# Graph attention on one core: two turns for tiles in each step, one on either side of a list, weights one turn later, and the end reordered

## What was changed

A step now has two turns for tiles. `tile_turns` gives every tile a turn h: turn 2k stands at the start of step k, ahead of the list, and turn 2k + 1 behind the list, ahead of `take_top`. In a turn VectorE first makes the weights of the tiles of the turn before, then the logits of its own. Shortlists and lists move from the end of a step to the beginning of the next. TensorE weighs the tiles of an odd turn after the second chunk of the next step, and those of an even turn after the last chunk of their own step. At the end the list of the last unit comes first, then the tiles that are left, and `check_all` moves behind them; `check_last` moves behind the last `finish`.

```diff
-INDEX_LAG = 2.3
-ROWS_LAG = -0.6
-SUMS_LAG = 2.05
+TURNS = 2
+INDEX_LAG = 2.45
+LANDING = 0.2
+TURN_AT = (0.4, 1.05)
+SUMS_AT = (1.45, 2.0)
...
+def tile_turns(units):
+
+    turns, summed, free = [], [], FIRST_GATHER
     for u in units:
         for t in range(u.tile0, u.tile0 + u.n):
             free = max(free, u.final + INDEX_LAG, summed[t - RING] if t >= RING else 0.0) + GATHER_STEPS
-            step = math.ceil(free + ROWS_LAG)
+            turn = TURNS * (math.floor(free) - 1)
+            while turn // TURNS + TURN_AT[turn % TURNS] < free + LANDING:
+                turn += 1
             if t >= 2:
-                step = max(step, steps[t - 2] + 1)
-            if u.final == STEPS - 1 or step >= STEPS:
-                step = max(step, STEPS, steps[t - 1] + 1)
-            steps.append(step)
-            summed.append(step + SUMS_LAG)
-    return steps
+                turn = max(turn, turns[t - 2] + 2, turns[t - 1])
+            summed.append(turn // TURNS + SUMS_AT[turn % TURNS])
+            if turn >= TURNS * STEPS:
+                turn = max(turn, turns[t - 1] + 1)
+            turns.append(turn)
+    return turns
...
+    def weighed(k):
+
+        return tiles(2 * k - 1) + tiles(2 * k)
...
@@ ScalarE, in step k, after the signs of chunk c
-                    if c == 0:
-                        exponents_of(k - 1)
+                    if c == 1:
+                        exponents_of(2 * k)
                     if c == (2 if k < STEPS - 1 else 3):
-                        normalise_of(k - 2)
...
+                        for t in weighed(k - 1):
+                            normalise(t)
+                    if c == CHUNKS - 1:
+                        exponents_of(2 * k + 1)
...
@@ TensorE, in step k
                     if c == 1:
-                        for t in tiles(k - 1):
+                        for t in tiles(2 * k - 1):
                             weigh(t)
                 if k - 1 in number:
                     turn_slots(number[k - 1])
...
+                for t in tiles(2 * k):
+                    weigh(t)
...
             merge(len(units) - 1)
+            for t in tiles(TURNS * STEPS - 1):
+                weigh(t)
             turn_slots(len(units) - 1)
...
+            for t in late:
+                weigh(t)
...
@@ VectorE
+            def turn(h):
+
+                for t in tiles(h - 1):
+                    make_weights(t, t + 1, 0, PAIRS)
+                for t in tiles(h):
                     make_logits(t, t + 1, 0, PAIRS)
...
             for k in range(STEPS):
-                u, ends = unit_of_step[k], k == STEPS - 1
-                logits_of(k)
+                turn(2 * k)
...
+                if k > 0 and ((k - 1 - unit_of_step[k - 1].first) % 2 == 1 or unit_of_step[k - 1].n == 1):
+                    shortlist(k - 1, unit_of_step[k - 1], listing)
+                if k - 1 in number:
+                    list_unit(number[k - 1], listing)
...
+                finish_of(k - 2)
+                invert_of(k - 1)
+                turn(2 * k + 1)
...
+                    take_top(k, unit_of_step[k])
...
                     place_unit(number[k - 1], listing)
...
-                if not ends:
-                    finish_of(k - 2)
-                    invert_of(k - 1)
...
-                if (k - u.first) % 2 == 1 or u.n == 1:
-                    shortlist(k, u, listing)
-                if not ends:
-                    weights_of(k)
-                if k in number:
-                    list_unit(number[k], listing)
...
+            shortlist(STEPS - 1, units[-1], listing)
+            for t in tiles(TURNS * STEPS - 1):
+                make_weights(t, t + 1, 0, PAIRS)
+            list_unit(number[STEPS - 1], listing)
+            finish_of(STEPS - 2)
+            invert_of(STEPS - 1)
             place_unit(number[STEPS - 1], listing)
-            finish_of(STEPS - 3)
-            invert_of(STEPS - 2)
-            weights_of(STEPS - 1)
-            for k in range(STEPS, last_step):
-                logits_of(k)
-                finish_of(k - 2)
-                invert_of(k - 1)
-                weights_of(k)
-            finish_of(last_step - 2)
-            invert_of(last_step - 1)
-            check_all(setup)
+            before = tiles(TURNS * STEPS - 1)
+            finish_of(STEPS - 1)
+            for t in before:
+                invert(t)
+            for t in late[:-1]:
+                make_logits(t, t + 1, 0, PAIRS)
+                make_weights(t, t + 1, 0, PAIRS)
+                for of in before:
+                    finish(of)
+                if t > late[0]:
+                    invert(t - 1)
+                before = [t - 1] if t > late[0] else []
             for n, lo, hi in portions(last_tile):
                 make_logits(last_tile, n, lo, hi)
                 make_weights(last_tile, n, lo, hi)
                 if lo == 0:
-                    finish_of(last_step - 1)
+                    for of in before:
+                        finish(of)
+                    invert(last_tile - 1)
+            finish(last_tile - 1)
+            check_all(setup)
             invert(last_tile)
+            finish(last_tile)
             check_last(setup)
-            finish(last_tile)
```

More of the change, by code:

```diff
@@ L59 @@
 HEAD = BATCHES // CHUNKS
+TURNS = 2
+FIRST_GATHER = 9.0
 GATHER_STEPS = 0.85
-INDEX_LAG = 2.3
-ROWS_LAG = -0.6
-SUMS_LAG = 2.05
+INDEX_LAG = 2.45
+LANDING = 0.2
+TURN_AT = (0.4, 1.05)
+SUMS_AT = (1.45, 2.0)
 PORTIONS = ((0, 4), (4, 6), (6, 8))
@@ L95, in all_units @@
     return units
-def tile_steps(units):
-    steps, summed, free = [], [], 0.0
+def tile_turns(units):
+    turns, summed, free = [], [], FIRST_GATHER
     for u in units:
@@ L140, in gat_kernel, with tiles @@
     number = {u.final: i for i, u in enumerate(units)}
-    step_of = tile_steps(units)
+    turn_of = tile_turns(units)
     tiles_at = {}
[L143 to L148, removed]
+    for t, h in enumerate(turn_of):
+        tiles_at.setdefault(h, []).append(t)
+    last_tile = TILES - 1
+    late = [t for t, h in enumerate(turn_of) if h >= TURNS * STEPS]
+    octets_at = {turn_of[t] // TURNS: t // OCTET for t in range(OCTET, TILES, OCTET)}
+    def tiles(h):
+        return tiles_at.get(h, [])
+    def weighed(k):
+        return tiles(2 * k - 1) + tiles(2 * k)
     def shortlists_of(u):
@@ L569, in _, with exponents_of @@
             rectify(0)
-            def exponents_of(k):
-                for t in tiles(k):
+            def exponents_of(h):
+                for t in tiles(h):
                     exponents(t, t + 1, 0, PAIRS)
-            def normalise_of(k):
-                for t in tiles(k):
-                    normalise(t)
             for k in range(STEPS):
@@ L582, in _ @@
                         rectify_beside(k * CHUNKS + c)
-                    if c == 0:
-                        exponents_of(k - 1)
+                    if c == 1:
+                        exponents_of(2 * k)
                     if c == (2 if k < STEPS - 1 else 3):
-                        normalise_of(k - 2)
-            for k in range(STEPS, last_step + 1):
-                exponents_of(k - 1)
-                normalise_of(k - 2)
+                        for t in weighed(k - 1):
+                            normalise(t)
+                    if c == CHUNKS - 1:
+                        exponents_of(2 * k + 1)
+            for t in weighed(STEPS - 1) + tiles(TURNS * STEPS - 1):
+                normalise(t)
+            for t in late[:-1]:
+                exponents(t, t + 1, 0, PAIRS)
+                if t > late[0]:
+                    normalise(t - 1)
             for n, lo, hi in portions(last_tile):
@@ L728, in _ @@
                     turn_slots(number[k - 1])
-                for t in tiles(k + 1):
-                    if t % OCTET == 0 and t > 0:
-                        spread_s1(t // OCTET)
+                for t in tiles(2 * k):
+                    weigh(t)
+                if k + 2 in octets_at:
+                    spread_s1(octets_at[k + 2])
             merge(len(units) - 1)
+            for t in tiles(TURNS * STEPS - 1):
+                weigh(t)
             turn_slots(len(units) - 1)
-            for k in range(STEPS - 1, last_step + 1):
-                for t in tiles(k):
-                    weigh(t)
+            for t in late:
+                weigh(t)
             pe.wait_ge(flag_ready, 1)
@@ L1015, in check_last, with finish_of @@
                 nc.vector.tensor_tensor(checks[:, 0:1], checks[:, 5:6], checks[:, 6:7], ALU.max).then_inc(checks_ready, 1)
-            def logits_of(k):
-                for t in tiles(k):
+            def turn(h):
+                for t in tiles(h - 1):
+                    make_weights(t, t + 1, 0, PAIRS)
+                for t in tiles(h):
                     make_logits(t, t + 1, 0, PAIRS)
-            def weights_of(k):
-                for t in tiles(k):
-                    make_weights(t, t + 1, 0, PAIRS)
+            def finish_of(k):
```

(65 more changed lines are left out.)

## The computation

```python
h = jnp.maximum(_layernorm(x, axis=-1), 0.0)
g = h @ W1 + b1
e = leaky_relu((g @ a1)[:, None] + (g @ a2)[None, :] + b2, 0.2)
attention = softmax(jnp.where(adj > 0, e, -1e12), axis=1)
out = x + elu(attention @ g)
```

## Where the time went without the edit

| what | before |
|---|---|
| median of 3 runs | 905.42 us (905.01 to 906.88) |
| the profiled execution: its time, its span | 906.28 us, 904.4 us |
| busy, share of the span: TensorE, VectorE, ScalarE, GpSimd | 69%, 61%, 66%, 62% |
| DMA, whole span | 337.15 MB, mean 373 GB/s |
| DMA in the last two fortieths of the span | 58 and 50 GB/s |
| mean granted TensorE clock | 0.816 of full speed |

### One profiled run, no edit

How to read it: one execution, slowest core, us unless ns; L and a number is a source line. 1 busy time by engine, 2 the same in 40 slices (tenths; PEclk the granted TensorE clock), 3 DMA queues, 4 the chain that set the end, 5 groups by cost and what they waited for, 6 DMA issues and landing times.

```text
span 904.4 us, 10522 instructions
## 1 busy us (share of the span) xinstructions
PE 623.8 (69%) x2690; PEld 392.5 (43%) x2728; DVE 548.4 (61%) x2490; ACT 598.4 (66%) x500; POOL 558.6 (62%) x570
## 2 busy tenths in 40 slices
PE   1888885474867667766786867767676676857475
PEld 1565662142544444543553434434443344524254
DVE  8888677453374746465465655474736665586833
ACT  2666567776767686777677777777777767777121
POOL 3222211677777777777757675747576677775642
PEclk9999998676878887877879786877868788787686
DMA  7999999999999999999999999999999999999821
GB/s 301 374 394 395 407 379 403 406 399 396 385 382 402 398 399 401 392 399 401 387 377 401 401 400 404 400 399 400 401 400 399 383 393 399 387 395 374 293 58 50
DMA packets 76734, 337.15 MB, mean 373 GB/s; under 512 B 15590, under 2 KB 29994, under 8 KB 43904
## 3 DMA queue, kind: packets, MB, share of 16 engines
q1 hardware_dynamic: 47664, 279.07, 78.5%
q0 software_dynamic: 29008, 57.39, 17.7%
HBM read 344.85 MB, written 16.81 MB: 400 GB/s over the span
## 4 chain that ended last, share of the span: by engine, by line
PE 30%; DMA 29%; DVE 25%; issue 7%; ACT 5%; POOL 4%; SPq 0%; POOLq 0%; DVEq 0%; ACTq 0%
DMA adj_sb<-adj 24%; PE ps L695 20%; DVE winners L838 7%; PE ps L654 5%; DMA x_sb<-x 4%; ACT signs L529 4%; POOL gathered L512 4%; DVE remaining L848 3%; PE ps L624 3%; DVE shortlists L845 2%; DVE exp_out L941 1%; DVE stats L749 1%; DVE x_sb L944 1%; DMA gathered<-table,index 1%; DVE slots L845 1%
## 5 line engine op out<-in xcount | busy, mean ns | idle before, releaser
L512 POOL DMA_INDIRECT gathered<-table,index x512 | 517.6, 1011 | 214.9 <-issue 153.6
L529 ACT ACTIVATE signs<-adj_sb,below 128x2048 bf16<-128x2048 int32 x256 | 508.7, 1999 | 137.4 <-DMA adj_sb<-adj 111.3
L695 PE MATMUL ps<-gathered,weights 128*128 128x258 f32 x1024 | 332.5, 496 | 87.7 <-DVE weights L925 77.3
L695 PEld LDWEIGHTS ps<-gathered,weights 128*128 128x128 f32 x1024 | 257.1, 257 | 174.7 <-issue 98.0
L838 DVE MAX8 winners<-ps 128x8 f32<-128x128 f32 x512 | 107.1, 281 | 202.2 <-PE ps L654 202.0
L654 PE MATMUL ps<-signs,scaled 128*64 128x512 bf16 (+2 forms) x1016 | 176.6, 416 | 74.0 <-ACT signs L529 73.4
L654 PEld LDWEIGHTS ps<-signs,scaled 128*64 128x64 bf16 (+2 forms) x1024 | 53.8, 109 | 157.9 <-ACT signs L529 102.2
L498 POOL DMA_DIRECT2D table<-gathered x32 | 22.8, 714 | 96.3 <-DVE s_cols L781 96.3
L624 PE MATMUL ps<-w_ext,gathered 128*128 128x258 f32 x256 | 63.3, 390 | 11.1 <-DVE s_cols L781 10.5
L555 ACT ACTIVATE exps<-logits,zero_col 128x64 f32<-128x64 f32 (+1 forms) x66 | 22.0, 338 | 63.5 <-DVE logits L909 63.4
L563 ACT ACTIVATE relu_out<-ps,recip 128x256 f32<-128x256 f32 x64 | 29.6, 463 | 45.5 <-DVE recip L936 45.3
(11 more groups left out here) (99 smaller groups left out, 441.1 us busy)
## 6 DMA issues: line engine op xcount, KB each, us to landing
adj_sb<-adj SPq DMA_DIRECT2D x256, 1024.0 KB, 13.1
table<-gathered POOLq DMA_DIRECT2D x32, 257.0 KB, 11.1
gathered<-table,index POOLq DMA_INDIRECT x512, 2.7
out<-x_sb SPq DMA_DIRECT2D x7, 1024.0 KB, 11.6
x_sb<-x POOLq DMA_DIRECT2D x13, 512.0 KB, 13.8
x_sb<-x SPq DMA_DIRECT2D x3, 512.0 KB, 8.1
out<-x_sb SPq DMA_DIRECT2D x1, 512.0 KB, 3.4
w_ext<-L_gnn_W SPq DMA_DIRECT2D x1, 256.0 KB, 3.7
```

Of the source, the lines that this page charges most:

```text
L512: pool.indirect_dma_start(out=gathered[:, t % RING, q, 0:ROW], out_offset=None, in_=table, in_offset=bass.IndirectOffsetOnAxis(ap=index[:, ...
L529: nc.scalar.activation(signs[:, n % SIGN_RING, :, :], adj_sb[:, n % ADJ_RING, :, :], ACT.Sign, bias=below[:, :]).then_inc(signs_done, 1)
L695: last = nc.tensor.matmul(out_ps[q], weights[:, q, i, :], gathered[:, t % RING, i, :], start=(i == 0), stop=(i == PAIRS - 1))
```

## A guess before measuring

The prediction took full DMA engines to bound the middle and GpSimd's wait and gathers the end. Terms 1 + 11.7 + 3 and a few tenths, about 15.5 us off 905.4, gave 890 us, 883 to 899 in 8 cases of 10.

## Measured

The edit cost 3.4% of the run time.

| what | before | after |
|---|---|---|
| median | 905.21 us (4 runs) | 936.02 us (935.3 to 936.39, 4 runs) |
| ratio, with 95% interval | 1 | 1.0339 (1.032 to 1.0358) |
| span of the profiled execution | 904.4 us | 934.5 us |
| ScalarE's last signs end | 837.85 us | 883.43 us |
| from there to the end | 66.55 us | 51.07 us |

The change made the kernel 3.4% slower; 890 us was forecast. The last two lines of the table, from the timelines of ScalarE, split the span: the stream of `adj` ends 45.6 us later, and what follows it is 15.5 us shorter.

A forecast was written before the change was run, and what follows sets the result against it.

The forecast's parts named there:

- The middle can only win, because no bytes move: In the middle, DMA engines full at 393 and 398 GB/s: reordering can win only a 3 us gap, counted as 1.
- The strongest way to slower: At lists, ScalarE and TensorE wait for the odd turn before signs: 0.4 us in some 55 steps, near 912 us; slower 0.08.
- The end gives 11.7 us in the gathers and 3 us behind them: At the end, tile 62 starts near 857 us, gathers end near 877.6 instead of 889.35; last reciprocal 3 us sooner after them.
- a few tenths less: At the very end, the last checks placed behind the last finish give a few tenths of a us.
- Lists and row numbers come when they did: Ahead of the last gathers, lists and row numbers keep their times, so tile 62 can start near 857 us.

## Afterwards

### Why the prediction was wrong

The prediction was 890 us, and 936.02 us was measured (ratio 1.0339). It put the middle of the kernel at 1 us gained; there the stream of `adj` ended 45.6 us later.

**The main cause.** The change moved VectorE's reciprocals from ahead of a list to behind it, while ScalarE's normalising, which needs them, stands between the signs of chunk 2 and of chunk 3. So at each list ScalarE stops taking signs until the list is over (none from 564.63 to 572.76 us in step 36), TensorE waits for the last chunk (8.62 us), and maxima, row numbers and gathers come late. Meanwhile no buffer of the stream comes free, and the DMA rate falls, from 402 to 125 GB/s in the 4 us from 572 us on. ScalarE's wait for reciprocals between 200 and 830 us went from 18.1 to 131.5 us, and the last signs ended at 883.43 instead of 837.85 us. With normalising moved one chunk back, behind the last signs of the step, and nothing else, the changed kernel took 899.27 us, 0.9898 of the time before instead of 1.0339. The kernel before with nothing but its reciprocals put behind the list took 924.92 us instead of 905.33.

**What makes it twice as dear.** The change also put the logits of some tiles ahead of the list, where they wait for rows that the list before had asked for. Put into the kernel before by itself, that cost nothing (903.95 instead of 905.33 us). Together with the first wait it makes a loop of rows, logits, list, reciprocal, signs, maxima, row numbers and gathers, in which every unit of tiles waits for the unit before. The ratios to the kernel before, with the two waits in or out of the way, are these (in the changed kernel the logits were taken out by moving nine tiles behind their lists, the reciprocal wait by moving normalising behind a step's last signs):

| which of the two waits is there | kernel before, waits put in | changed kernel, waits taken out |
|---|---|---|
| neither | 1 | 0.9848 |
| logits ahead of the list | 0.999 | 0.9898 |
| reciprocal wait | 1.0219 | 1.0098 |
| both | 1.05 | 1.0339 |

From neither to the reciprocal wait alone it is 2.2% and 2.5% (1.0098 / 0.9848); to the logits alone, nothing and 0.5%, which the intervals of the two runs leave open; to both, 5.0% in either kernel. The third row, in both columns, is what calls the reciprocal wait the main cause. The two together cost more than their sum in both kernels. In the changed kernel the loop is seen in the chain of waits: a period of 54.0 to 55.2 us per unit of four tiles, from one gather's rows to the next unit's, against 49.3 us for the bare stream before. Moving the nine tiles behind their lists (917.99 us) shortened the loop and did not open it: the chain still came back to gathered rows, after 50.3 to 54.0 us for a unit in the middle. With normalising moved as well (895.3 us) the `adj` loads lead the chain again.

Point by point:

- *The middle can only win, because no bytes move.* This is the step that failed: a loss in the middle was put at nothing. DMA at a share of 1.01 says what bounds the stream as long as ScalarE frees its buffers in time; it says nothing of a new order in which ScalarE does not. From 490 to 755 us the share fell to 0.92 and the rate from 398 to 351 GB/s. The new order of ScalarE and VectorE was not followed through a step with a list: in the trace before, a list runs from 542.93 to 551.76 us with the reciprocal at 542.85 us ahead of it, and the diff puts it behind.
- *The strongest way to slower: ScalarE and TensorE wait for the odd turn behind the list; 22 us more than forecast, 912 us.* Near the right mechanism: what ScalarE waits for is the reciprocal just ahead of that turn, behind the same list. It was sized by a guess of 0.4 us a step, and given 8 chances in 100; the stream ended 45.6 us later, or 47 us later than the forecast, which had counted on 1 us gained. What was there is a wait of 4.6 to 8.7 us at each list, in a loop that takes some 5 us longer for each unit of four tiles than the stream did.
- *The end gives 11.7 us in the gathers and 3 us behind them.* Right in both sums, though not in all parts of the second. Tile 58 is weighed by 889.02 us, 12.7 us ahead of its slot's next gather, the 32 last gathers took 41.7 instead of 53.1 us, 11.4 us less, and from the last gather's end to the end of the span it is 12.0 us (922.51 to 934.5) instead of 15.05 us, 3.1 less. From the last gather to the last reciprocal it is 6.0 instead of 10.0 us, although the eight checks, which the forecast had out of the way, still stand between. From there to the end it is 0.9 us more, where the forecast had a few tenths less: the last two checks now follow the last `finish`, and they and GpSimd's use of them lie on the chain that ends last. In all, from the last signs to the end, 51.07 instead of 66.55 us. The changed kernel with both waits out of the way kept this (49.7 us) and took 895.3 us, 0.9848 of the time before.
- *Lists and row numbers come when they did.* Wrong, for the same reason: the last maxima are over at 895 instead of 848 us.

The Trainium skill, page "TensorE: Matmul & The Clock Gate", section "Architectural detail: the array is 16× 32×32, not 1× 128×128", says that the queues of ScalarE and VectorE are strictly first in, first out. This case's trace agrees: in step 36 ScalarE ran no sign behind its waiting activation, and then three in a row in 5.79 us, with no wait for a load between them.

Open: with both waits out of the way the last signs end at 844.02 us, still 6.2 us later than before; the delay grows along the stream (2 us at the end of step 31, 5 us at step 51), and which part of the change it comes from is not shown. In the changed kernel the reciprocal wait was taken out by moving ScalarE's normalising, in the kernel before it was put in by moving VectorE's reciprocal; the two columns of the table agree to 0.6%, but are not the same edit. Nor does the loss arise at the same place: with both waits put into the kernel before, the signs of step 31 already end 14 us late and the last ones 45 us; in the changed kernel it is 5 us at step 31 and 46 us at the end. So the equal 5.0% is in part a coincidence, and what makes the two waits dear together is shown by the chain for the changed kernel only.

### What to carry to other kernels

When a diff reorders one engine, take each result that another engine waits for in the midst of its own stream, and see whether a long piece of work now stands ahead of it: here a 9 us list ahead of a reciprocal of 0.15 us held up the engine that frees the stream's buffers. A resource that is full before the change bounds what can be gained, not what can be lost. A wait that costs nothing alone can lengthen a loop between engines that another wait has closed. Here it was the consumer's wait that paid most to take out, which was one chunk's difference in ScalarE's order.

### What was not expected of the hardware

- Five buffers of 1 MB do not cover a stop of some 8 us. The loads took a median of 13.1 us from issue to landing over the span before, and about 3.1 us per load passed at the full rate (49.3 us for the 16 loads of a unit, by the chain of waits before), so by estimate four or five loads in flight are just what the full rate takes. While signs stop in step 36, the transfers already issued keep the DMA engines full for some 7 us (402 GB/s until 572 us) and then run out (125 GB/s). After the change the median landing was 11.1 us, and 9.1 us among the 75 loads from 490 to 755 us, against 13.5 us among 86 loads before. By estimate from these figures that is 2.6 loads in flight on average instead of 4.4: fewer in flight, each faster, and the sum slower.
- The eight short checks, moved toward the end, still stood ahead of the last reciprocal: they ran from 926.87 to 928.47 us, the last matmuls ended at 927.23 us, and the copy ahead of the reciprocal began at 928.50 us, so they held the last reciprocal up by 1.3 us.
